# A new load order at the start, chunk 0's softmax and root on ScalarE and VectorE, and moved work in the first and last turns

## The diff under test

Loads: SyncE issues the three mask loads right after the store of the powers, then xT(1), x(0) and w_o, and only then the gate-up weights; ACT issues the small columns ahead of its weight load. VectorE rounds the first half of xT(0). Chunk 0's softmax moves from GpSimd to ACT's exponential with VectorE's subtraction, sum, reciprocal and product; the first norm's root moves from GpSimd's power to ACT's square root with VectorE's reciprocal and product. Each new function's table is loaded by a small activation ahead of it, and the one for Silu moves behind x1T_high(0). xT_low(1) is split around chunk 0's first gate. Chunk 1's blend of batch 1 goes from GpSimd to VectorE. In the last two turns the pairs of group 1 are made in halves ahead of x1T_low, and the low parts of the group go from GpSimd to VectorE. The first attention product's parts are put in another order.

```diff
             sp.dma_start(powers_dram.rearrange("k (j p) -> (k j) p", p=P), power_rows[:]).then_inc(powers_out, 16)
-            load_xT(1)
-            sp.dma_start(wo_raw, w_o).then_inc(wo_in, 16)
             sp.wait_ge(powers_out, 16)
             for k in range(NK):
                 sp.dma_start(wmask[:, k, P:SC],
...
+            load_xT(1)
+            load_x(0)
+            sp.dma_start(wo_raw, w_o).then_inc(wo_in, 16)
             load_gate_up(sp, 0)
-            load_x(0)
             load_gate_up(sp, 1)
...
# GpSimd
-            gate_softmax(0)
             pool.wait_ge(wlo, 2 + 2)
             low_gate_up(0, 0, 0)
             low_gate_up(0, 0, 1)
-            first_stats()
             gate_softmax(1)
...
-            blend(1)
+            blend(1, (0,))
...
-            for k in range(2):
-                hs_low(CHUNKS - 2, 1, k)
             stats2(CHUNKS - 2)
...
# ScalarE
-            act.dma_start(wqk_raw[:, 0:4 * D], w_qk[:, 0:4 * D]).then_inc(wqk_in[0], 16)
             act.dma_start(cols[:], columns).then_inc(small_in, 16)
+            act.dma_start(wqk_raw[:, 0:4 * D], w_qk[:, 0:4 * D]).then_inc(wqk_in[0], 16)
...
             for k in range(KT):
                 act.wait_ge(wqk_in[k], 16)
                 high(wqk_h[:, k], wqk_raw[:, k * 4 * D:(k + 1) * 4 * D], whi_qk)
-                xT_high(0, (k,))
+            act.wait_ge(xT_hi, 1)
+            xT_high(0, (1,))
             act.wait_ge(wvg_in, 16)
             high(wvg_h[:].rearrange("p k d -> p (k d)"), wvg_raw, whi)
+            act.activation(early[:, 1], zeros[:, 0:8], ACT.Exp).then_inc(early_done, 1)
             first_highs()
             v_copy(0, ps_y)
             mask_diagonal(0)
+            act.wait_ge(gate_step, 1)
+            act.activation(zexp[:], zexp[:], ACT.Exp).then_inc(gate_step, 1)
             mask_diagonal(1)
             mask_diagonal(2)
             act.wait_ge(v_done, PAIRS)
             xT_high(1)
-            act.activation(early[:], zeros[:, 0:8], ACT.Silu).then_inc(early_done, 1)
+            act.activation(early[:, 2], zeros[:, 0:8], ACT.Sqrt).then_inc(early_done, 1)
             gate_up_high(0, 0)
...
             qk_high(1, 0, ps_g)
             qk_high(1, 1, ps_g)
+            act.wait_ge(const_set, 6)
+            act.wait_ge(ssq1_done, NT)
+            act.activation(rstd1[:], meanvar[:, :, 1], ACT.Sqrt, bias=eps_col[:]).then_inc(rstd1_step, 1)
             first_norm(0)
             first_norm(1)
             x1T_high(0)
+            act.activation(early[:, 3], zeros[:, 0:8], ACT.Silu).then_inc(early_done, 1)
             v_copy(1, ps_y)
             gate_up_high(1, 1)
...
# VectorE
             def first_norm(tiles):
+                dve.wait_ge(rstd1_step, 1)
+                dve.reciprocal(rstd1[:], rstd1[:]).then_inc(rstd1_step, 1)
                 dve.wait_ge(rstd1_step, 2)
                 dve.wait_ge(moment_step, 1)
+                dve.tensor_tensor(shift1[:], nmean1[:], rstd1[:], ALU.mult).then_inc(first_shift, 1)
...
# end of turn(c): the turn without a next chunk is c = 6
                 if turn_more:
                     xT_low(n + 1)
-                pair_up(c, 1, 0)
+                    pair_up(c, 1, 0)
+                    qk_low(n + 1, 0)
+                    pair_up(c, 1, 1)
+                    qk_low(n + 1, 1)
+                else:
+                    for i in range(2):
+                        for step in range(3):
+                            one_pair(c, 1, i, step)
+                    beaten(c, 1, 3)
+                x1T_low(n)
                 if turn_more:
-                    qk_low(n + 1, 0)
-                pair_up(c, 1, 1)
-                if turn_more:
-                    qk_low(n + 1, 1)
-                x1T_low(n)
-                pair_up(c, 1, 2)
-                beaten(c, 1)
+                    pair_up(c, 1, 2)
+                    beaten(c, 1)
                 tilted(c, 1)
                 kept(c, 1)
...
# last_turn(c), p = c - 1
                 select(p, 1, 1)
+                hs_low(p, 1, 0)
                 times_up(c, 0, 2)
-                one_pair(c, 0, 0)
-                one_pair(c, 0, 1)
+                hs_low(p, 1, 1)
+                one_pair(c, 0, 0, 0)
+                one_pair(c, 0, 0, 1)
                 times_up(c, 0, 3)
-                one_pair(c, 0, 2)
+                one_pair(c, 0, 0, 2)
                 for step in range(3):
-                    one_pair(c, 1, step)
-                dve.wait_ge(hs_lo, c * 4)
+                    one_pair(c, 0, 1, step)
                 times_up(c, 1, 0)
...
# first_turn()
                 gate(1, 1, ps_a[0])
+                first_blend(1, 1)
                 pair_up(0, 0, 0)
+                bl_low(1)
                 pair_up(0, 0, 1)
-                bl_low(1)
                 times_up(0, 1, 0)
...
# VectorE's opening
+            dve.wait_ge(xT_loaded[0][0], 16)
+            dve.tensor_copy(xT_h[:, 0], xT_in[0][:, 0]).then_inc(xT_hi, 1)
             qk_weights_low(0)
-            xT_low(0, (0,))
             dve.wait_ge(powers_turned, 1)
             dve.tensor_copy(power_rows[:], ps_a[0][0:NK * (NG + 1), 0:P]).then_inc(power_rows_ready, 1)
+            xT_low(0, (0,))
...
             gate_max(0)
+            dve.wait_ge(zmax_ready, 1)
+            dve.tensor_tensor(zexp[:], v_sb[:, :, NK * D:NK * D + NK], zmax[:].unsqueeze(2).to_broadcast([P, NT, NK]),
+                              ALU.subtract).then_inc(gate_step, 1)
             first_mask(0, ps_u[1])
+            dve.wait_ge(gate_step, 2)
+            dve.tensor_reduce(zsum[:], zexp[:], mybir.AxisListType.X, ALU.add).then_inc(gate_step, 1)
+            dve.wait_ge(gate_step, 3)
+            dve.reciprocal(zsum[:], zsum[:]).then_inc(gate_step, 1)
             first_mask(1, ps_g[1])
+            dve.wait_ge(gate_step, 4)
+            dve.tensor_tensor(gates[:], zexp[:], zsum[:].unsqueeze(2).to_broadcast([P, NT, NK]),
+                              ALU.mult).then_inc(gates_ready, 1)
             first_mask(2, ps_u[0])
...
             first_mask(5, ps_y[1])
-            xT_low(1)
+            xT_low(1, (0,))
             gate(0, 0)
             first_blend(0)
+            xT_low(1, (1,))
             gate(0, 1, ps_a[0])
             first_blend(1)
```

More of the change, by code:

```diff
@@ L127, in seq_postln_kernel @@
         end_rstd = sb("end_rstd", [P, NT], F32)
-        early = sb("early", [NK, 8], F32)
+        early = sb("early", [NK, 4, 8], F32)
+        eps_col = sb("eps_col", [P, 1], F32)
         ps_g = [psum(f"ps_g{k}") for k in range(2)]
@@ L284, in _ @@
             pool.memset(mhalf[:], -0.5).then_inc(const_set, 1)
+            pool.memset(eps_col[:], EPS).then_inc(const_set, 1)
             pool.wait_ge(ident_step, 1)
@@ L296, in gate_softmax @@
                 zsum3 = zsum[:].unsqueeze(2)
-                done = n * 5
+                done = n * 5 - 1
                 pool.wait_ge(zmax_ready, n + 1)
@@ L311, in gate_softmax, with blend @@
                                    ALU.mult).then_inc(gates_ready, 1)
-            def blend(n):
-                for b in range(CB):
+            def blend(n, batches=range(CB)):
+                for b in batches:
                     t = slice(2 * b, 2 * b + 2)
@@ L317, in blend @@
                     pool.tensor_tensor(bl[:, t], gated[:, t, 0, :], gated[:, t, 1, :], ALU.add).then_inc(bl_step, 1)
-                    pool.wait_ge(bl_step, n * CB - CB + b + 1)
+                    pool.wait_ge(bl_step, n * CB - CB + b if n > 1 else 1)
                     pool.tensor_tensor(bl[:, t], bl[:, t], gated[:, t, 2, :], ALU.add).then_inc(blended, 1)
@@ L349, in stats2 @@
                 deviation2(c)
[L351 to L359, removed]
             def low_gate_up(g, w, k):
@@ L381, in norm2 @@
                                        ALU.add).then_inc(y_end_ready if part else y_ready, 1)
[L383 to L387, removed]
             def turn(c):
@@ L431, in high @@
                 act.activation(dst, src, ACT.Copy).then_inc(signal, 1)
+            act.dma_start(cols[:], columns).then_inc(small_in, 16)
             act.dma_start(wqk_raw[:, 0:4 * D], w_qk[:, 0:4 * D]).then_inc(wqk_in[0], 16)
-            act.dma_start(cols[:], columns).then_inc(small_in, 16)
             act.wait_ge(const_set, 1)
-            act.activation(early[:], zeros[:, 0:8], ACT.Sigmoid).then_inc(early_done, 1)
+            act.activation(early[:, 0], zeros[:, 0:8], ACT.Sigmoid).then_inc(early_done, 1)
             act.wait_ge(small_in, 16)
@@ L468, in bl_high @@
                     act.wait_ge(bl_first, CB)
+                elif n == 1:
+                    act.wait_ge(bl_first, CB + 1)
+                    act.wait_ge(blended, 1)
                 else:
-                    act.wait_ge(blended, n * CB)
+                    act.wait_ge(blended, n * CB - 1)
                 high(blhl[:, :, 0], bl[:], bl_hi)
@@ L755, in first_norm, with first_blend @@
                                       rstd1[:, t:t + 1], ALU.add, ALU.mult).then_inc(x1_ready, 1)
```

(31 more changed lines are left out.)

## The program it belongs to

```python
def attn(x, Wq, Wk, Wv, Wo, Wg, decay_logits, out_scale):
    q = x @ Wq
    gate = softmax(x @ Wg, axis=-1)
    diff = pos[None, :] - pos[:, None]
    causal = (diff > 0)
    expn = maximum(diff - 1, 0)
    for i in range(3):
        k, v = x @ Wk[i], x @ Wv[i]
        w = sigmoid(decay_logits[i]) ** expn * causal
        scores = einsum('btd,bsd->bts', q, k) * w[None]
        blended += gate[..., i:i+1] * einsum('bts,bsd->btd', scores, v)
    return blended @ Wo * out_scale

def ffn(x, w_gate, w_up, w_down):
    h = silu(x @ w_gate) * (x @ w_up)
    return sparsify_2to4(h) @ w_down      # the 2 largest |h| of every 4

x = layernorm(x + attn(x))
x = layernorm(x + ffn(x))
```

## Baseline

| | before |
|---|---|
| median of three runs | 411.44 us (410.62 to 411.55) |
| the profiled execution, its own time | 411.23 us |
| its span | 409.4 us |
| PE busy | 398.0 us (97%) |
| DVE busy | 324.5 us (79%) |
| ACT busy | 195.3 us (48%) |
| POOL busy | 152.3 us (37%) |
| chain that ended last | PE 83%, DVE 9%, ACT 2%, issue 2%, POOL 2%, DMA 1% |

### Profiler output for the unedited kernel

How to read it: one execution, slowest core, us unless ns; L and a number is a source line. 1 busy time by engine, 2 the same in 40 slices (tenths; PEclk the granted TensorE clock), 3 DMA queues, 4 the chain that set the end, 5 groups by cost and what they waited for, 6 DMA issues and landing times.

```text
span 409.4 us, 6620 instructions
## 1 busy us (share of the span) xinstructions
PE 398.0 (97%) x2499; PEld 351.5 (86%) x2499; DVE 324.5 (79%) x559; ACT 195.3 (48%) x404; POOL 152.3 (37%) x202
## 2 busy tenths in 40 slices
PE   7989999999999999999999999999999999999994
PEld 4878878899888988989888898989988898887893
DVE  3864799968979588877979679795887869688996
ACT  5655347432845146360673408542383515634542
POOL 2438324042641426331470326405164234615015
PEclk9999999999999999999999999999999999999998
DMA  5983031700046000730009000360005100010003
GB/s 150 294 268 80 0 105 26 206 2 2 1 103 180 2 0 2 179 105 1 2 6 249 29 2 0 68 166 2 0 2 129 52 2 1 2 51 0 2 0 104
DMA packets 19378, 26.33 MB, mean 64 GB/s; under 512 B 1801, under 2 KB 14994, under 8 KB 19346
## 3 DMA queue, kind: packets, MB, share of 16 engines
q1 hardware_dynamic: 19058, 25.77, 22.4%
q10 hardware_dynamic: 288, 0.13, 0.2%
HBM read 12.52 MB, written 4.20 MB: 41 GB/s over the span
## 4 chain that ended last, share of the span: by engine, by line
PE 83%; DVE 9%; ACT 2%; issue 2%; POOL 2%; DMA 1%; POOLq 0%; ACTq 0%; DVEq 0%
PE ps_g L1073 7%; PE ps_u L1073 7%; PE ps_u L1075 6%; PE ps_u L1074 6%; PE ps_g L1074 6%; PE ps_g L1075 6%; PE ps_y L1223 6%; PE ps_y L1225 6%; PE ps_y L1224 6%; PE ps_a L1138 4%; PE ps_a L1074 3%; PE ps_a L1075 3%; PE ps_a L1073 3%; PE ps_a L1156 2%; PE ps_a L1155 2%
## 5 line engine op out<-in xcount | busy, mean ns | idle before, releaser
L485 ACT ACTIVATE sil_all<-ps_g 128x512 f32<-128x512 f32 x64 | 37.7, 591 | 107.6 <-PE ps_g L1075 107.6
L791 DVE TENSOR_TENSOR h_all<-sil_all,ps_u 128x512 f32<-128x512 f32 x64 | 43.7, 683 | 30.0 <-PE ps_u L1075 25.4
L1223 PE MATMUL ps_y<-wd_h,hs_h 128*128 128x256 f32 x224 | 64.5, 288 | 0.0
L1225 PE MATMUL ps_y<-wd_h,hs_l 128*128 128x256 f32 x224 | 62.5, 279 | 0.0
L1224 PE MATMUL ps_y<-wd_l,hs_h 128*128 128x256 f32 x224 | 62.5, 279 | 0.0
L491 ACT ACTIVATE habs<-h_all 128x512 f32<-128x512 f32 x64 | 40.1, 626 | 34.8 <-DVE h_all L791 30.6
L1073 PE MATMUL ps_g<-x1T_h,wgu_h 128*128 128x512 f32 x128 | 52.0, 406 | 0.7 <-DVE h_all L791 0.5
L1073 PE MATMUL ps_u<-x1T_h,wgu_h 128*128 128x512 f32 x128 | 51.5, 402 | 0.0
L1074 PE MATMUL ps_g<-x1T_l,wgu_h 128*128 128x512 f32 x128 | 50.6, 395 | 0.0
L1075 PE MATMUL ps_g<-x1T_h,wgu_l 128*128 128x512 f32 x128 | 50.5, 395 | 0.0
L1075 PE MATMUL ps_u<-x1T_h,wgu_l 128*128 128x512 f32 x128 | 50.5, 395 | 0.0
(11 more groups left out here) (242 smaller groups left out, 1013.8 us busy)
## 6 DMA issues: line engine op xcount, KB each, us to landing
xT_in<-in_x_t SPq DMA_DIRECT2D x16, 256.0 KB, 4.5
xin<-in_x SPq DMA_DIRECT2D x8, 512.0 KB, 5.2
qdup<-qk SPq DMA_DIRECT2D x14, 256.0 KB, 3.5
kst<-k SPq DMA_DIRECT2D x28, 128.0 KB, 2.8
out_y<-x SPq DMA_DIRECT2D x7, 512.0 KB, 3.7
h_all<-in_w_gu SPq DMA_DIRECT2D x4, 512.0 KB, 8.2
kst<-qk SPq DMA_DIRECT2D x14, 128.0 KB, 3.8
x<-in_w_down SPq DMA_DIRECT2D x1, 512.0 KB, 9.9
```

The lines of the kernel that those rows point to most:

```text
L485: act.activation(sil[m % 2], ps_g[m % 2][:], ACT.Silu).then_inc(sil_ready, 1)
L791: dve.tensor_tensor(h[g][:, m], sil[m % 2], ps_u[m % 2][:], ALU.mult).then_inc(h_ready, 1)
L1223: pe.matmul(dst, hs_h[g][:, m, cols], wd_h[:, g, j], start=opens, stop=False, skip_group_check=True)
L1225: mm = pe.matmul(dst, hs_l[g][:, m, cols], wd_h[:, g, j], start=False, stop=closes, skip_group_check=True)
```

## Measured

The kernel needs nearly the same time, 0.22% less.

| | before | after |
|---|---|---|
| median | 411.59 us (20 runs, 410.62 to 412.47) | 410.74 us (20 runs, 409.96 to 411.49) |
| the profiled execution, its own time | 411.23 us | 410.2 us |
| its span | 409.4 us | 408.4 us |
| POOL busy | 152.3 us (37%) | 140.7 us (34%) |
| DVE busy | 324.5 us (79%) | 326.7 us (80%) |

The ratio after to before is 0.9978, with a 95% interval of 0.997 to 0.9985: 0.85 us faster, by 0.2%.

The account below looks back on a forecast made before the run. TensorE was taken to set the pace over most of the span, so only its gaps could be won. 0.4 + 0.3 - 0.7 - 0.55 gave about -0.55 us, and somewhat better with less late weights: 410.7 us, range 409.2 to 412.0.

Parts of the forecast that it names:

- the opening: Stretch to the first norm: blend's rounding 0.4 us later behind later gate-up weights, plus 0.3 us lost at the root.
- 1.25 us won later: TensorE's waits removed behind the opening: 0.7 us at batch 1's blend in the first turn, 0.55 us in the last.
- somewhat better: Addition to the sum of about -0.55 us, without its own size: if the gate-up weights are less late, 410.7 us.
- the last turn: Last turn of the kernel: moving low parts and pairs removes a TensorE wait of 0.55 us.
- The root: First norm: ACT's root replaces GpSimd's 1.04 us power but stands behind k's rounding; norm at about 28.3, 0.3 us lost.
- The blend: First turn: batch 1's blend on VectorE removes TensorE's 0.7 us wait for the blend's low part.

## Looking back

### Why the time came out as forecast although the opening did not

**The main cause.** The kernel became 0.85 us faster because the load of the small columns went out first on ACT's queue: with that one swap undone it took 411.44 us, a ratio of 1.0 to the kernel before (0.9986 to 1.0015), against 410.74 us with it. The gain hangs on the end of the kernel too: with the pairs and low parts of the last two turns put back as they were it took 411.31 us. What the other parts of the change won was used up by what they cost, as told below.

The columns start a chain: decay, powers, their store, the masks, and all bulk behind them in SyncE's order. Issued 0.45 us earlier (0.72 instead of 1.17), they let the decay begin 1.32 us earlier (3.08 instead of 4.40) and the powers' store 1.22 us earlier. The mask loads went out 1.83 us earlier (6.89 instead of 8.72), which is the work of two changes: with the swap of the columns undone they went out at 8.30, with SyncE's loads put back in their old order at 8.19. VectorE's wait of 0.91 us for the second mask was gone in both of these runs, so either change ends it. What the early columns gave is the bulk: the first gate-up weights, with 512 KB more ahead of them, were still rounded at 17.84 us instead of 18.57, and with the columns late at 19.18.

**The sum was right by compensation.** The forecast was 410.7 us. Its terms, an opening 0.7 us slower and 1.25 us won later, make 410.9 from the 411.44 us of before; the last 0.2 us ("somewhat better") had no row. Measured in the profiled executions, the opening was 0.82 us faster, the first turn's blend won 0.65, the last turn 1.17, and four boundaries between chunks lost 1.33 together. That an opening wrong by 1.5 us and losses of 1.33 us that it did not foresee nearly cancel is luck.

**The step that failed: the opening.** The prediction moved the weights 0.8 us later and the rounding of the blend 0.4, because x(0) now goes ahead of the weights, and set against it only the stalls of the masks. It put the swap of the columns at nothing, although it was in the diff and the trace had the decay waiting for them until 4.40 us. What it did work out comes near once that swap is undone: the weights were then rounded 0.61 us later than before, the blend 0.25, and the first norm came 0.48 us later (28.48 instead of 28.00), where 0.7 was forecast. In five executions with the same opening loads the weights began between 17.84 and 18.54 us, and the opening won between 0.28 and 0.82 us, so its exact size scatters; its sign does not. SyncE's new order of masks and bulk, which the prediction argued about, is worth nothing that can be measured behind early columns: with its loads put back in the old order the kernel took 410.36 us.

**The root: its own cost was right, the price of moving it was not.** The prediction said that the square root would stand behind the rounding of k on ACT and cost 0.3 us although it replaces a power of 1.04 us. From the blend's rounding to the first norm it was 6.66 us before, 6.93 after, and 6.65 with the root put back on GpSimd: 0.28 us lost. But with the root back the whole kernel took 409.64 us, 1.1 us less than with the change; the rest is the three boundaries below. The extra table loads took 1.28 us each, and none of TensorE's waits stands behind them; the one for Silu held back the first Silu (0.29 us earlier than before, the second 0.82): VectorE waited for it, TensorE did not. The Trainium skill, page "ScalarE: Activation LUTs", section "What ACT_TABLE_LOAD costs", gives about 1283 ns for a load and about 1380 ns more for a drain at every switch to another set. The trace agrees on the load and shows no such drain: the square root's load, 14.80 to 16.08 us, began 0.02 us behind ACT's operation ahead of it, and the next operation began at 16.09.

**The blend: right.** TensorE's wait of 0.7 us is gone and the marks behind it moved by 0.65 us.

**The last turn: its wait was right, the boundary ahead of it was missed.** The prediction took 0.55 us from one wait of TensorE. That wait is gone, and with the end put back as it was it is there again with 0.57 us, and the kernel took 411.31 us, 0.57 slower than with the change. There GpSimd's low parts stretched a pass of VectorE to 2.88 us, which takes 0.68 after. The turn itself won more than the wait, 1.17 us, and the boundary ahead of it lost 0.54, since VectorE's half passes now run without a gap beside GpSimd's root and norm: its power took 1.34 us instead of 1.03, and the norm's two operations 2.26 instead of 1.84. That the net of the two, 0.63 us, is so near the forecast is luck in part.

**What was missing altogether: three boundaries.** Those to chunks 2, 5 and 6 lost 0.79 us, far from anything that the change touches. At chunks 2 and 5 a short power of GpSimd for the norm's root took 1.9 to 2.1 us instead of 1.04, because VectorE's pass on the magnitudes had begun ahead of it, by 0.23 us at chunk 2 and 0.04 at chunk 5; where the power began 0.11 us ahead of that pass it kept its 1.04. The order was lost by one late start on each engine: GpSimd stood 2.71 us before the operation ahead of the power instead of 2.37, VectorE 1.23 us before its last product of chunk 4 instead of 0.84. The late starts hang on the place in each engine's stream: five idle instructions added to GpSimd's brought chunk 2's power back to 1.04 us and left chunk 5's at 2.07; four added to VectorE's brought chunk 5's back to 1.04 and left chunk 2's at 1.90. At chunk 6 it was a late start alone: GpSimd's norm began after 0.51 us of idle instead of 0.20, and after 0.20 again with five instructions more. The root's move had shortened GpSimd's stream and lengthened VectorE's; with it undone all three boundaries lost nothing and the kernel took 409.64 us.

That two engines hold each other up like this is what the Trainium skill says of them, page "SBUF — State Buffer", section "Who interferes with whom": a VectorE instruction with two SBUF inputs contends with a GpSimd instruction that reads SBUF, and the order of issue decides which of them is blocked. The trace agrees in both directions: 1.89 us against 1.04 for GpSimd's power, 2.88 against 0.68 for VectorE's pass.

**What stays open.** What an instruction at a certain place of a stream waits for when it starts 0.3 to 0.4 us late. The traces give a strong hint: among the transfers of 8 KB that they record as instructions, one begins 0.6 to 0.7 us behind each of the three late starts (112.95, 256.21 and 308.55 us), and they move with the idle instructions: GpSimd's to 107.57 and 301.35 us with five in its stream, VectorE's to 250.98 with four in its own. So the late starts go with an engine's loading of its next instructions. That this is what holds the engine up is not shown, since each transfer begins behind the late start. Also open is why the turn at the end won 1.17 us where its wait was 0.55.

### What to carry to other kernels

Before pricing a new load order, find the smallest load that the longest chain of small steps starts from, and follow it to the end: here 24 bytes per partition, moved ahead of one weight load, were worth more than the order of all the bulk. An operation moved to a faster engine starts when that engine's fixed order lets it, so price the wait ahead of it with it. Where two engines that hold each other up arrive close together in every iteration (here 0.11 us apart), any edit that adds or removes instructions far away can turn their order; compare the iterations in the trace one by one before a difference of a few tenths is put down to the edit.

### What the runs showed of the hardware that was not expected

Issuing a load of 3 KB ahead of one of 128 KB on the same queue, 0.45 us earlier, let its reader start 1.32 us earlier; over all profiled executions the reader began at 3.06 to 3.46 us with the small load first and at 4.40 and 4.59 with it second. An engine started a fixed instruction 0.3 to 0.4 us late in every profiled execution of the kernels that shared its stream up to there, and the late start moved to another instruction with four or five added. An 8 KB transfer of instructions began 0.6 to 0.7 us behind each of these late starts in the kernel with the change. The marks of one and the same opening differed by up to 0.54 us between profiled executions (0.28 to 0.82 us won), most of it from when the gate-up weights landed.
